# A gated cross-attention and mixture-of-experts kernel: more filler products ahead of the attention, and another order at the probability transposes and the first split pair

**Profile.** How to read it: one execution, slowest core, us unless ns; L and a number is a source line. 1 busy time by engine, 2 the same in 40 slices (tenths; PEclk the granted TensorE clock), 3 DMA queues, 4 the chain that set the end, 5 groups by cost and what they waited for, 6 DMA issues and landing times.

```text
span 72.6 us, 1117 instructions; the slowest of 8 cores (71.0 to 72.7 us)
## 1 busy us (share of the span) xinstructions
PE 66.3 (91%) x339; PEld 49.2 (68%) x339; DVE 56.9 (78%) x143; ACT 45.4 (62%) x64; POOL 32.4 (45%) x50
## 2 busy tenths in 40 slices
PE   5999688299999999999999999999999999989960
PEld 2355475188968888887557488888888888858730
DVE  1337586926578899998679999999999999999350
ACT  0707662837949989999999939659989920000000
POOL 5201742092099215049999866734851422200000
PEclk9999999955999999999999999999999999999999
DMA  0896999999996999991037799527070599950004
GB/s 0 215 194 156 235 193 249 285 278 274 327 350 170 231 215 214 257 314 47 0 142 282 293 377 341 217 90 289 0 284 5 208 334 341 354 208 0 0 0 144
DMA packets 4901, 14.73 MB, mean 203 GB/s; under 512 B 800, under 2 KB 1312, under 8 KB 4896
## 3 DMA queue, kind: packets, MB, share of 16 engines
q0 software_dynamic: 2448, 9.18, 38.8%
q1 hardware_dynamic: 2016, 5.01, 24.6%
q10 hardware_dynamic: 432, 0.48, 2.8%
HBM read 7.59 MB, written 0.26 MB: 108 GB/s over the span
## 4 chain that ended last, share of the span: by engine, by line
PE 64%; DVE 12%; DMA 9%; issue 7%; POOL 4%; POOLq 0%; DVEq 0%
PE banks L884 11%; PE banks L878 10%; PE banks L879 10%; PE banks L910 7%; DMA pa_s<-in_pa 5%; PE banks L922 5%; PE banks L851 5%; DMA g_hi<-up_raw 4%; PE banks L918 4%; PE banks L919 4%; DVE g_lo L659 3%; PE banks L901 2%; DVE own L652 2%; POOL sigma L383 2%; POOL rstd L376 1%
## 5 line engine op out<-in xcount | busy, mean ns | idle before, releaser
L878 PE MATMUL banks<-x_hi,up_hi 128*128 128x512 f32 x34 | 14.7, 434 | 0.0
L652 DVE TENSOR_TENSOR own<-own,banks 128x1024 f32<-128x1024 f32 x11 | 13.2, 1215 | 1.3 <-ACT own L515 1.3
L511 ACT ACTIVATE own<-banks 128x1024 f32<-128x1024 f32 x13 | 13.2, 1035 | 0.6 <-PE banks L884 0.6
L515 ACT ACTIVATE own<-own 128x1024 f32<-128x1024 f32 x13 | 13.5, 1078 | 0.0
L884 PE MATMUL banks<-x_lo,up_hi 128*128 128x512 f32 x34 | 13.4, 395 | 0.0
L324 POOL TENSOR_TENSOR up_lo<-up_raw,up_hi 128x512 fp32r<-128x512 f32 (+1 forms) x8 | 9.0, 1142 | 9.6 <-DVE own L650 3.7
L879 PE MATMUL banks<-x_hi,up_lo 128*128 128x512 f32 x34 | 13.3, 390 | 0.0
L659 DVE TENSOR_TENSOR g_lo<-own,g_hi 128x1024 fp32r<-128x1024 f32 x9 | 11.4, 1273 | 0.0
L918 PE MATMUL banks<-g_hi,dn_hi 128*128 128x512 f32 x26 | 10.1, 390 | 0.0
L919 PE MATMUL banks<-g_hi,dn_lo 128*128 128x512 f32 x26 | 10.1, 390 | 0.0
L337 POOL TENSOR_TENSOR dn_lo<-dn_raw,dn_hi 128x384 fp32r<-128x384 f32 (+1 forms) x8 | 8.7, 1089 | 2.7 <-DVE g_lo L659 2.7
(11 more groups left out here) (157 smaller groups left out, 98.4 us busy)
## 6 DMA issues: line engine op xcount, KB each, us to landing
g_hi<-own POOLq DMA_DIRECT2D x9, 512.0 KB, 3.2
g_hi<-up_raw POOLq DMA_DIRECT2D x4, 512.0 KB, 3.1
dn_raw<-in_dn SPq DMA_DIRECT2D x2, 576.0 KB, 13.0
dn_hi<-in_dn POOLq DMA_DIRECT2D x2, 576.0 KB, 9.4
up_raw<-in_up SPq DMA_DIRECT2D x2, 512.0 KB, 7.7
up_raw<-in_up SPq DMA_DIRECT2D x1, 640.0 KB, 10.3
up_hi<-in_up POOLq DMA_DIRECT2D x1, 640.0 KB, 6.3
up_raw<-in_up SPq DMA_DIRECT2D x2, 256.0 KB, 3.9
```

The source lines that it names most:

```text
L511: act.activation(act_t[j], h_ps[SLOT_OF[j]], ACT.Relu).then_inc(s_relu, 1)
L515: act.activation(act_t[j], act_t[j], ACT.Square).then_inc(s_sq, 1)
L652: dve.tensor_tensor(act_t[j], act_t[j], weight.unsqueeze(1).to_broadcast([P, PAIR, NTOK]), ALU.mult).then_inc(s_g[j], PAIR)
L878: pe.matmul(h, up_hi[:, i, :], x_hi[:], start=True, stop=False)
```

**Timings so far.**

| | before |
|---|---|
| time, median of 3 runs | 74.81 us (74.67 to 76.37) |
| the profiled execution's own time | 74.55 us |
| its span, the page | 72.6 us |
| spans of cores 0 to 7 | 72.5, 72.2, 72.6, 72.6, 71.0, 72.7, 72.3, 72.7 us |
| mean granted TensorE clock of cores 0, 2, 3 | 0.976 |
| mean granted TensorE clock of cores 1, 4, 5, 6, 7 | 1.000 |
| TensorE busy | 66.3 us (91%) |
| VectorE busy | 56.9 us (78%) |
| ScalarE busy | 45.4 us (62%) |
| GpSimd busy | 32.4 us (45%) |

**Reference program.**

```python
# xattn: head size 8, one head repeated 16 times
q = layernorm(x) @ Wq + bq; k = ctx @ Wk + bk; v = ctx @ Wv + bv
s = q @ k.T / sqrt(128)
s = (s - mean(s)) / (std(s, ddof=1) + 1e-8) + where(mask, -1e-32, 0)
x = x + tanh(g_xattn) * (tile(softmax(s) @ v, 16) @ Wout + bout)
# ffn: 64 experts in 8 groups, top 4 groups, top 8 experts, one shared expert of 256
h = layernorm(x)
scores = sigmoid(h @ router_w.T)
weights = top 8 of (scores + bias) in the 4 best groups, normalised, times 2.5
routed = sum over experts e of weights[:, e] * (relu(h @ up[e])**2 @ down[e])
shared = relu(h @ shared_up)**2 @ shared_down
x = x + tanh(g_ffn) * (routed + shared)
```

**Change tried.** Two fillers are put behind the products for the bias columns, ahead of the transposes of x, and two behind y's product. Ahead of the first transpose of the probabilities there are four fillers where there were two; they and that transpose now stand ahead of the product for the output bias's centred column (`bc_ps`), which had stood ahead of the fillers; one more filler stands behind the second transpose. At the first split pair (pair 3) the low part of its down product moves in between the two units of up product 12, its high part stays ahead of them. On GpSimd the rounding DMA of split pair 9 moves behind one more slice of the low halves of the down weights. No result changes.

```diff
--- before.py
+++ after.py
@@ -113,7 +113,7 @@
 SQ_EARLY = 5
 SQ_LAG = 2
 WARM = 8
-BETWEEN = 2
+BETWEEN = 4
 MAX_STEPS = (17,)
 UP_HI_ACT = 6
 LO_LAG = 3
@@ -420,10 +420,13 @@
             dn_low(pool, 1)
             high(FULL_FIRST + 2)
             high(FULL_FIRST + 3)
-            for k in range(4, 7):
-                slice_after(k - 3, k - 2)
-                high(FULL_FIRST + k)
+            slice_after(1, 2)
+            high(FULL_FIRST + 4)
+            slice_after(2, 3)
+            high(FULL_FIRST + 5)
+            slice_after(3, 4)
             slice_after(4, 5)
+            high(FULL_FIRST + 6)
             slice_after(5, 6)
             high(FULL_FIRST + 7)
             slice_after(6, 7)
@@ -784,6 +787,8 @@
                                     start=(k == 0), stop=(k == 1))
             ins.then_inc(s_colp, 1)
 
+            filler(o_ps)
+            filler(o_ps)
             pe.wait_ge(l_x, 16)
             for t in range(NT):
                 ins = pe.transpose(xT_ps[t // 2][:, tile(t % 2)], x_s[:, t, :], ident[:])
@@ -801,6 +806,8 @@
                 pe.wait_ge(s_xT, t // 2 + 1)
                 ins = pe.matmul(yT_ps[t * DP:(t + 1) * DP], w_pad[:, 0, :], xT[:, tile(t)], start=True, stop=True)
             ins.then_inc(s_yTp, 1)
+            filler(x2c_ps)
+            filler(x2c_ps)
 
             pe.wait_ge(s_kT, 1)
             pe.wait_ge(s_col, 1)
@@ -834,14 +841,17 @@
                 ins.then_inc(s_vwp, 1)
 
             pe.matmul(x2h_ps[1], cmat[:], xT[:, HALF[1]], start=True, stop=False)
+            for _ in range(BETWEEN):
+                filler(banks[:, 2])
+            def transpose_probs(i):
+                pe.wait_ge(s_pn, i + 1)
+                pe.transpose(pT_ps[i], p_n[:, 2 * i:2 * i + 2, :].rearrange("p t k -> p (t k)"), ident[:]).then_inc(s_pTp, 1)
+
+            transpose_probs(0)
             pe.wait_ge(s_bo, 1)
             pe.matmul(bc_ps, cmat[:], bias_o[:], start=True, stop=True).then_inc(s_bcp, 1)
-
-            for _ in range(BETWEEN):
-                filler(banks[:, 2])
-            for i in range(2):
-                pe.wait_ge(s_pn, i + 1)
-                pe.transpose(pT_ps[i], p_n[:, 2 * i:2 * i + 2, :].rearrange("p t k -> p (t k)"), ident[:]).then_inc(s_pTp, 1)
+            transpose_probs(1)
+            filler(banks[:, 2])
 
             def attention(out, i, cols, start, stop):
 
@@ -910,6 +920,11 @@
                         ins = pe.matmul(o_ps, dn_raw[:, i, :], act_t[j][:, k], start=False, stop=False)
                     ins.then_inc(s_down, 1)
                     return
+                down_high(j)
+                down_low(j)
+
+            def down_high(j):
+                units = range(j * PAIR, (j + 1) * PAIR)
                 pe.wait_ge(l_ghi[j], 16)
                 for i in units:
                     pe.wait_ge(s_dnlo[index_of(i, DN_PIECES)], 1)
@@ -917,6 +932,9 @@
                     hi = g_hi[j % NG_T][:, k, :]
                     pe.matmul(o_ps, dn_hi[:, i - SPLIT.start, :], hi, start=False, stop=False)
                     pe.matmul(o_ps, dn_lo[:, i - SPLIT.start, :], hi, start=False, stop=False)
+
+            def down_low(j):
+                units = range(j * PAIR, (j + 1) * PAIR)
                 pe.wait_ge(s_lo, j - FULL_FIRST + 1)
                 for k, i in enumerate(units):
                     ins = pe.matmul(o_ps, dn_hi[:, i - SPLIT.start, :], g_lo[j % NG_T][:, k, :], start=False,
@@ -985,7 +1003,21 @@
                     shared_weights()
                 if j == ROUTED_WEIGHTS:
                     routed_weights()
-            for j in range(NPAIR):
+            for j in range(FULL_FIRST):
+                for i in UP_AFTER.get(j, ()):
+                    up_product(i)
+                down_product(j)
+
+            up_product(*UP_AFTER[FULL_FIRST])
+            down_high(FULL_FIRST)
+            first, second = range(PAIR * UP_AFTER[FULL_FIRST + 1][0], PAIR * UP_AFTER[FULL_FIRST + 1][0] + PAIR)
+            up_high_x(first)
+            up_low_x(first)
+            down_low(FULL_FIRST)
+            up_high_x(second)
+            up_low_x(second)
+            down_product(FULL_FIRST + 1)
+            for j in range(FULL_FIRST + 2, NPAIR):
                 for i in UP_AFTER.get(j, ()):
                     up_product(i)
                 down_product(j)
```

**After the run.** Run time went up by 1.4%.

| | before | after |
|---|---|---|
| time, median of 4 runs | 75.16 us (74.67 to 76.37) | 76.11 us (75.96 to 76.28) |
| the profiled execution's own time | 74.55 us | 75.96 us |
| slowest core's span in it | 72.7 us | 73.9 us |

The ratio of after to before is 1.0142, with a 95% interval of 1.0087 to 1.0196: the change makes the kernel slower, by 1.4%. The ratio is formed from fast runs alone, so it is not quite the quotient of the two medians. 76.11 us lies above the range of the prediction (73.1 to 75.7).

What follows compares the result with a forecast made beforehand. TensorE was taken to bound the kernel. Core 4's 71.0 us plus 0.55 for later inputs and 0.3 for early fillers gave a 71.9 us span, 0.8 below 72.7; forecast time 74.0 us, range 73.1 to 75.7.

Steps and rivals of the forecast that it cites:

- the likeliest case: Whole kernel: added fillers keep every core at full pace, a usual core's span is 71.9 us, and the time 74.0 us.
- the early stretch: Early products at half pace on core 7, value products 3.24 us against 1.99 on core 3; fillers were to end it.
- The sum for a fast core: Span of a usual core at full pace: 71.0 + 0.55 + 0.3 = 71.9 us, 0.8 less than 72.7.
- The slack ahead of the scores: Bias copy ends at 6.91, VectorE starts the scores at 7.57 us, held by GpSimd: 0.66 us of filler cost absorbed.
- The early fillers were to cost 0.3 us: Four fillers in the early chain: 0.9 us together at full pace, about 0.3 us left after 0.66 of slack.
- The term of 0.55 us: Start of the kernel: a usual core ends 0.55 us later than core 4, its inputs coming at 14.75 against 14.20.
- The late slow stretch: Attention product on core 3, 2.90 us against 1.58 on core 4; the added fillers were to keep full pace there.
- the fillers at the transposes of the probabilities: Three added fillers fall into TensorE's 1.18 us idle wait for the probabilities and cost nothing.
- The reordering of the first split pair: First split pair: the new order moves no work and ends no wait that TensorE shows; put at zero.
- The case against: Core 7 stays slow early: four fillers add 1.8 us, two at transposes up to 0.4; time 76.6 us.

**Why the prediction was wrong.**

**The main cause.** The four early fillers are paid for at half pace, on cores where TensorE is still slow when they come, and of eight cores some nearly always are: the four transposes of x take 1.12 us on them and 0.66 on the others. On such a core they put VectorE's first work on the scores from 8.51 to 10.11 us. Put alone into the kernel before, they give the same 10.11 us, and the slowest span of cores 4 to 7 (those of cores 0 to 3 were lengthened on that chip by a lower granted clock, with and without the fillers) goes from 72.7 or 72.8 us to between 73.5 and 73.7. On a core at full pace the same four fillers cost 0.15 us, and when the whole change was given twelve opening fillers in place of eight, all eight cores were at full pace behind them and took 3.22 or 3.23 us from the first early pair to the scores, as a fast core of the change does, against 10.11 - 5.15 = 4.96 us on a slow one. With the whole change the slowest span is 73.9, against 72.7, and the time 76.11 against 75.16 us.

**The step that failed** is the condition of the likeliest case: that the fillers keep every core at full pace, so that a usual core ends at 71.9 us and the kernel at 74.0. They cannot do this for the early stretch, as they stand behind its begin. The first pair starts at 5.15 us on a core that has been at half pace since its first instruction, takes 1.04 us, and the transposes behind it still take 1.12 us, where a fast core needs 0.66. The pace comes up only behind the second pair, which still takes 1.06 us, too late to pay: the way from the transposes to the scores grew from 3.36 to 3.99 us. By their spans (73.7 to 74.0 us) three or four of eight cores were in this state in every run of the change. Four cores had been in the profile of before, where the transposes at 1.12 us on cores 1, 5, 6 and 7 could be read; the prediction looked at the cure and not at when it comes.

The Trainium skill, page "TensorE: Matmul & The Clock Gate", section "What's actually happening", says that the watch kept on TensorE's activity runs on by itself and does not begin anew with the kernel, so that the same kernel has more or fewer slow matmuls from run to run. The runs of the change fit this: with one program, the trace has cores 3, 4, 6 and 7 fast at 5.5 us and cores 0, 1, 2 and 5 slow, and by the spans it was cores 3, 4 and 5 that were slow in the next.

**The sum for a fast core held, in part by luck.** Forecast 71.9 us; measured 71.8, 72.1, 71.9 and 72.0. The slack ahead of the scores was used up as said: their line, which had waited for GpSimd, waits for ScalarE's copy now, at 8.13 us. But two of its terms were off and cancelled. The early fillers were to cost 0.3 us and cost 0.15 (from the place of the first pair to the scores, 3.22 us against 3.07), and the filler behind the second transpose of the probabilities, put at nothing, cost 0.16. The term of 0.55 us, by which a usual core is behind the fastest, was read as late inputs. The trace of before shows inputs as the lesser part: on core 3 TensorE waited 0.16 us for a load, but its eight opening fillers took 3.57 us where those of core 4, which ended at 71.0 us, took 3.17, so that 0.4 us of it is the pace of the opening fillers.

**The late slow stretch did go,** as forecast. On core 3 the product of probabilities and values takes 1.60 us where it took 2.90. It was worth nothing to the time, because cores with the late stretch (72.5 to 72.6 us) and cores with the early one (72.2 to 72.7) ended alike before; to gain, both had to go. In one run of the kernel with the first early pair alone all eight spans were 71.4 to 71.9 us, so that by them no core had either, and it took 73.79 us; nothing is known to make that the usual case.

**That the fillers at the transposes of the probabilities cost nothing** was nearly right. With the early fillers present TensorE waits 0.28 to 0.31 us ahead of the first transpose behind all four, so they are free. The filler behind the second transpose is not: from the first transpose to the attention product it is 1.30 us, against 1.14 on core 4 before and with the early fillers alone, hence 0.16 us. And with the early fillers taken out, a core slow at the start has no wait there, and the two added ones cost 0.43 us, about the 0.4 that the prediction had for that case.

**The reordering of the first split pair was put at zero, and that was right** as far as the traces go. From the router's logits to the end of the span it is 51.25 to 51.38 us before, 51.29 to 51.52 after, 51.31 to 51.44 on four cores with the new order of the split pair alone.

**The case against, which the prediction named itself, had the mechanism:** a core that stays slow early, with no slack behind the fillers. It had the time at 76.6 us. The measured 76.11 is lower because its cost was mis-sized. The four fillers cost 0.96 + 0.63 = 1.6 us at the scores, measured with each pair by itself, and not 1.8; and only 1.16 us are left at the logits, 0.19 of them from the parts behind the scores, as the value products come back from 3.29 to 1.99 us and a wait returns that takes up the fillers at the transposes. The case was given too little weight: one such core of eight is enough, and four of eight had been there.

**What to carry to other kernels.**

A filler costs what the pace at that moment and the slack behind it make of it: a pair takes 0.61 us at full pace and 1.04 at half, and two pairs put the scores off by 0.15 us on a fast core and by 1.60 on a slow one. Put where the pace is already low, it is paid at the dear price exactly where it is wanted. Before adding one, look at each core for where its matmuls become fast, by the length of the same instruction on all cores, and ask whether the slowest core is of the kind that is cured. When two kinds of slow core end alike, curing one kind gains nothing, and whatever that cure costs the other kind is the result.

**What the runs showed of the hardware.**

- The granted clock in the records does not show the early stretch: it reads 1.00 on cores 5 and 7 from 4 to 14 us before, while the same four transposes take 1.12 us there and 0.66 on cores 0, 2 and 3. After the change two fillers take 1.04 us on the slow cores and 0.61 on the others. The late stretch it does show (0.50 from 16 to 18 us on cores 0, 2 and 3 before, which is the lower of the two levels).
- Eight fillers in a row, 3.57 us, did not settle the pace behind them: of cores with the same 3.57 us some ran the next transposes in 0.66 us and others in 1.12. With twelve in a row all eight cores were at 0.66 us, though on five of them the burst itself ran at half pace throughout (5.28 us).
- Two more fillers at 5.15 us, or at 7.05 us, shortened the early slow stretch on most cores and not on all: with either early pair alone the value products took 1.99 us on most of the slow cores and 2.88 to 3.33 us on the others (two of six with the first pair, one of four with the second), against 2.77 to 3.29 us on the four slow cores before. With the second pair alone the late stretch was still there on cores 0 and 5, where the attention product took 2.76 and 2.90 us.
